# Finer waits ahead of the by-group loads of a factorization-machine kernel

## The diff under test

Before, load 0 waits for 56 mask pieces (all of chunk 6, slot 0), load 1 for 64 (all of chunk 7, slot 1), and the others wait for nothing more. After, each of the four loads waits for the last piece whose columns it overwrites: load 0 for 54, load 1 for 60, load 2 for 62, load 3 for 63. The loads of group 7 have no wait of their own in either.

```diff
             for n, (g0, g1) in enumerate(GROUP_LOADS):
-                if n < SLOTS:
-                    sp.wait_ge(s_mask, (CHUNKS - SLOTS + n + 1) * CHUNK // PIECE)
+                s, at = GROUP_AT[g0]
+                end = at + (g1 - g0) * GCOLS
+                sp.wait_ge(s_mask, (CHUNKS - SLOTS + s) * CHUNK // PIECE + -(-end // (PIECE * BATCH)))
                 if n == 0:
                     sp.dma_start(x_ring[0][:, 0:QCOLS + g1 * GCOLS],
                                  x_all[:, REM_AT:REM_AT + QCOLS + g1 * GCOLS]).then_inc(s_groups[0], 16)
                 else:
-                    s, at = GROUP_AT[g0]
                     sp.dma_start(slot[s][:, at:at + (g1 - g0) * GCOLS],
                                  x_all[:, BY_GROUP_AT + g0 * GCOLS:BY_GROUP_AT + g1 * GCOLS]
                                  ).then_inc(s_groups[n], 16)
```

## The computation

```
B, F, D = 1024, 20000, 16
mask = (x > 0)                              # x: int32 [B, F], values 0 or 1
ev = mask @ emb_w                           # emb_w [F, D]
sum_sq = mask @ sum(emb_w * emb_w, axis=1)
second = 0.5 * (sum(ev * ev, axis=-1) - sum_sq)
y = g_bias + mask @ bias_w + second[:, None]
```

## Baseline

| | us |
|---|---|
| median of 3 runs | 201.38 (200.17 to 201.46) |
| profiled execution: time | 200.36 |
| profiled execution: span | 199.0 |
| PE busy | 69.3 |
| PE weight load busy | 58.1 |
| DVE busy | 109.8 |
| share of the span that the packets of the 16 DMA engines took | 97.4% |
| bytes moved | 83.31 MB, mean 419 GB/s |

### Its profile

The page is one execution under the profiler, slowest core; times in us unless marked ns, Lnnn a source line. Parts: engine busy times, 40 slices in busy tenths (PEclk is TensorE's granted clock), DMA queues, the critical chain, the costliest instruction groups (busy, mean ns, idle before and its releaser), DMA issues.

```text
span 199.0 us, 3241 instructions
## 1 busy us (share of the span) xinstructions
PE 69.3 (35%) x1264; PEld 58.1 (29%) x1264; DVE 109.8 (55%) x100; POOL 0.4 (0%) x5
## 2 busy tenths in 40 slices
PE   0000137304720571057006700760175016554744
PEld 0000025203620451046005500650164015443633
DVE  0699469208910990098019702960395049495976
POOL 0000000000000000000000000000000000000000
DMA  6999999999999999999999999999999989999992
GB/s 214 484 421 421 461 461 448 421 435 461 474 421 421 421 421 421 421 421 421 421 421 435 487 448 421 435 461 474 421 421 421 421 354 451 402 432 403 441 400 95
DMA packets 2737, 83.31 MB, mean 419 GB/s; under 512 B 432, under 2 KB 688, under 8 KB 1072
## 3 DMA queue, kind: packets, MB, share of 16 engines
q1 hardware_dynamic: 2736, 83.30, 97.4%
HBM read 83.30 MB, written 0.00 MB: 418 GB/s over the span
## 4 chain that ended last, share of the span: by engine, by line
DMA 76%; DVE 11%; PE 6%; issue 3%; DVEq 2%; SPq 1%
DMA x_ring<-x_all 76%; DVE masks L126 11%; PE acc L201 5%; DVEq L126 1%; SPq L102 1%; PE acc L243 1%; DVEq L145 1%; DVEq L142 0%; SPq L92 0%; SPq L88 0%; DVE sums L157 0%; DVE sq L195 0%; DVEq L184 0%; DVE y L195 0%
## 5 line engine op out<-in xcount | busy, mean ns | idle before, releaser
L126 DVE TENSOR_SCALAR masks<-x_ring 128x2048 bf16 (+3 forms) x83 | 92.8, 1159 | 76.5 <-DMA x_ring<-x_all 75.2
L201 PE MATMUL acc<-weights,masks 128*128 x1024 | 55.8, 222 | 94.2 <-DVE masks L126 94.2
L201 PEld LDWEIGHTS acc<-weights,masks 128*128 128x128 bf16 x1024 | 47.1, 120 | 102.8 <-issue 102.8
L243 PE MATMUL acc<-weights,masks 128*128 128x51 bf16 x224 | 12.7, 222 | 9.1 <-DVE masks L126 8.2
L243 PEld LDWEIGHTS acc<-weights,masks 128*128 128x128 bf16 x224 | 10.5, 120 | 11.3 <-issue 9.0
L212 PE MATMUL acc<-weights,ones 1*128 1x51 bf16 x8 | 0.5, 217 | 22.0 <-DVE weights L137 22.0
L212 PEld LDWEIGHTS acc<-weights,ones 1*128 1x128 bf16 x8 | 0.4, 113 | 22.0 <-DVE weights L137 22.0
L130 DVE TENSOR_TENSOR left<-raw 128x2528 f32<-128x2528 f32 x1 | 2.8, 2794 | 6.7 <-DMA raw<-w_all 6.7
L135 DVE TENSOR_TENSOR left<-raw,weights 128x2686 f32<-128x2686 f32 x1 | 3.0, 2958 | 0.0
L137 DVE TENSOR_TENSOR weights<-left,weights 128x2686 bf16<-128x2686 f32 x1 | 3.0, 2957 | 0.0
L131 DVE TENSOR_REDUCE emb_sq<-left 128x158 f32<-128x2528 f32 x1 | 2.8, 2787 | 0.0
(11 more groups left out here) (5 smaller groups left out, 0.5 us busy)
## 6 DMA issues: line engine op xcount, KB each, us to landing
x_ring<-x_all SPq DMA_DIRECT2D x1, 5504.0 KB, 22.5
x_ring<-x_all SPq DMA_DIRECT2D x1, 3584.0 KB, 11.6
x_ring<-x_all SPq DMA_DIRECT2D x2, 1792.0 KB, 17.4
raw<-w_all SPq DMA_DIRECT2D x1, 1343.0 KB, 5.9
x_ring<-x_all SPq DMA_DIRECT2D x1, 896.0 KB, 21.0
x_ring<-x_all SPq DMA_DIRECT2D x1, 384.0 KB, 21.5
x_ring<-x_all SPq DMA_DIRECT2D x1, 256.0 KB, 21.7
x_ring<-x_all SPq DMA_DIRECT2D x2, 128.0 KB, 21.5
```

Source lines behind the costliest of these rows:

```text
L126: return nc.vector.tensor_scalar(masks[m][:, cols], x, 0.0, None, ALU.is_gt)
L201: last = nc.tensor.matmul(acc[:, j, 0:PARTS * COLS], mask[:, j * P:(j + 1) * P], w, start=False, stop=False)
L243: last = nc.tensor.matmul(group_acc, masks[m][:, t % HALF * P:(t % HALF + 1) * P], weights_of(BY_TILE + t), start=False, stop=t == BY_GROU ...
```

## Measured

The kernel needs nearly the same time, 0.47% less.

| | before | after |
|---|---|---|
| median of 21 runs, us | 201.46 | 200.40 |
| lowest to highest, us | 200.17 to 202.55 | 200.25 to 200.64 |
| profiled execution: time, us | 200.36 | 200.31 |
| profiled execution: span, us | 199.0 | 199.0 |

The ratio is 0.9953, 95% interval 0.9937 to 0.9969: 201.46 x 0.0047 = 0.95 us less (0.62 to 1.27; the medians themselves differ by 1.06 us). The lowest times hardly differ; what went is the upper part of the spread, over 2 us wide before and 0.4 us after. The profiled execution of before, at 200.36 us, is one of the short ones, and it is as short as the one of after. So the two traces agree nearly everywhere except in SyncE's issues.

The account below looks back on a forecast made before the run. The prediction took the stage to be bound by the stream of x through one DMA queue. Its sum was 201.38 - 0.2, pulled a little to the middle of the three times of before: 201.1 us, range 200.1 to 201.9.

Parts of the forecast that it names:

- What bounds the stage: Stage the change touches: bound by the stream of x through one DMA queue, at 433 GB/s.
- the 5 us: Chain of waits, DMA step at issues of 171.5 to 172.8 us: earlier issue seems to offer 5 us, claimed not to count.
- The queue was never empty: Hand-over from load 0 to load 1: load 1 already issued 3.2 us before load 0 landed, so no empty queue.
- The gap to be closed: Stream of the four loads: took 30.1 us against 30.0 at 433 GB/s; at most 0.1 to 0.3 us closable.
- within 1%: Whole kernel: time stays within 1% of before, chance 0.86.
- The way to faster: DMA engines that run ahead idle before 171.5 us; little room given; faster by over 1% had chance 0.07.
- The strongest way to slower: Loads queued earlier take rate from load 0; landings some 2 us later, 203.4 us; slower by over 1% had chance 0.07.

## Afterwards

### Why the time fell by 0.95 us where 0.2 was forecast

**The main cause.** The earlier issue of load 1 (groups 3 and 4) is the whole gain. Before, SyncE issued it at 171.5 us, 3.2 us ahead of VectorE's start on load 0 (groups 0 to 2) at 174.7, and that is on the edge of what the queue needs to go from one load to the next without a break. Of 35 executions of before, 29 took 0.6 to 2.5 us longer than the shortest, the others hardly longer. Issuing loads 1 to 3 earlier alone gave 200.33 us against 201.42 for the kernel before beside it; issuing load 0 earlier alone gave 201.43 with the old spread. Issuing load 1 and those behind it just one mask piece (1.1 us) earlier than before gave 200.46 us with no time above 200.65. Issuing them 0.9 us later made every execution 202.3 us or more, and there the trace shows the break: five of the sixteen DMA engines began load 1 only at 174.8 to 175.8 us, in the microsecond from 174 us the queue moved 194 GB/s where 425 ran before, and load 1 landed 2.3 us later.

**What bounds the stage: right.** The forecast was that the stream through the one queue bounds this stage, and that the 5 us which the chain of waits puts at the issues of loads 1 to 3 do not count. In the profiled executions load 1 went out 4.9 us earlier and landed within 0.02 us of the same time (183.07 against 183.09), and the DMA step that ends the chain of waits began 2.1 us earlier and lasted 2.1 us longer. The 5 us that the chain seemed to offer were not there.

**"The queue was never empty": this step failed.** The forecast held that load 1, issued 3.2 us before load 0 landed, kept the queue busy, so that at most 0.1 to 0.3 us of gap could be closed. That took two things for granted. First, that a lead of 3.2 us, from the issue to VectorE's start on load 0, is a lead for the DMA engines. The engines end load 0 one after another from 173.3 to 174.2 us, so they leave only 1.8 to 2.7 us after the issue at 171.5; and with load 1 issued at 172.4 us its first packets started 1.2 us later on the first engine and about 3.4 us later on the last. The two ranges overlap, which fits that some executions lose time and others none; that an engine idles in the longer ones is argued from this, not seen. The Trainium skill, page "DMA: Bandwidth & Descriptors", section "Latency and other measured facts", gives about 600 ns to the first byte on the hardware path, which loads issued by SyncE take. By that figure, as an estimate, the lead of before would be ample; the 1.2 to 3.4 us measured in this kernel, behind running transfers of all 16 engines, decide.

Second, it took the profiled execution as the typical one. The rate worked out from its landings, 431 GB/s against 433 in the steady stream, was right for that execution, which took 200.36 us. The median of before was 201.38 in the times known then, and two of the three were 1.0 to 1.1 us longer than the profiled execution. That difference was known, was as large as the gain, and got no term in the sum. The gap to be closed was set at 0.1 to 0.3 us, and 0.2 went into the sum; it measured 0.95 (0.62 to 1.27).

**The time.** The forecast of 201.1 us, 200.1 to 201.9, holds the 200.4 us measured, and "within 1%" was the outcome. That is in part luck: the range was wide enough to reach from the shortest executions of before to half a microsecond above their median, while the gap behind the 0.2 us was sized from a short execution that lost next to nothing there. The way to faster that the forecast named and gave little room, DMA engines that idle before load 1 goes out at 171.5 us, comes close: engines idle ahead of load 1, but after its issue. None ended load 0 before 173.3 us, and with load 1 later five of them waited until 174.8 to 175.8.

**The strongest way to slower: did not come.** Loads queued earlier were to take rate from load 0 and bring the landings some 2 us later. VectorE started on load 0 at 174.63 us after and 174.66 before, and no time of after lies above 200.64 us.

**What stays open.** No profile caught one of the longer executions of the unchanged kernel: the three profiled with load 1 waiting for all 64 pieces (the kernel before twice, and once with load 0 alone issued earlier) took 200.19, 200.36 and 200.62 us, and in none of them does an engine idle more than 0.05 us between load 0 and load 1. Nearly all of the 0.26 us between the last two was there before load 1: VectorE started on load 0 at 174.90 us instead of 174.66. That the loss of the longer ones lies at the hand-over from load 0 to load 1 is concluded from the four experiments that moved load 1's issue, and from the trace of the one that moved it later; it is not seen in such an execution itself. Nor is it known what makes the start of load 1's packets vary.

### What to carry to other kernels

Where a queue must never run dry, compare the issue of each load with the first engine's end of the load ahead of it, and not with the landing, which is over a microsecond later. Here, with the lead read from one execution of each kernel, 2.9 us (170.4 to 173.3) was enough in all ten runs, 1.8 us (171.5 to 173.3) in 6 of 35, which took under 200.7 us, and 0.9 us (172.4 to 173.3) in none of ten. A profile is one execution: if its time lies at the bottom of the spread, its rows can't show what the median pays, and a change can be worth the whole distance between the two. An issue that the chain of waits ends on may still be worth nothing by its length, since earlier issue and longer queueing cancel.

### What was not expected of the hardware

A load of 3.67 MB issued at 172.38 us behind a running one began on the first DMA engine 1.2 us later and on the last about 3.4 us later, so the engines do not start a load together; it landed 2.3 us late where it was issued only 0.9 us late, because the landing waits for the last engine. The Trainium skill, page "DMA: Bandwidth & Descriptors", section "Queues, rings and completion order", says that each engine has a ring of its own for a queue; the ends of load 0 here, spread over 0.7 to 0.9 us, agree with that.
